# All K/V work first, four tiles worked together at the start, and a PSUM slot of its own for norms and path counts

## The chip, the cores and the metric

The kernel runs on the eight cores of one Trainium2 chip. Each core works on its own two batches of the input, and the cores don't talk to each other. The time is that of the slowest core, in microseconds (us). A core has a matrix engine (PE, with its weight loads as PEld), a vector engine (DVE), a scalar engine (ACT), GpSimd (POOL) and a sync engine (SP); here SP and POOL mainly issue DMAs. Each engine runs its instructions in the order in which the program gives them to it, and engines wait for each other by semaphores. TensorE's granted clock has two levels, 2.4 GHz (1.00 in the profile) and 1.2 GHz (0.50).

## The reference

A transformer layer with linear attention beside a tree-shaped feed-forward part, both on the same normalised input, for 16 batches of 2048 rows and a width of 1024:

```python
xn = layernorm(x)
q, k, v = feature(xn @ Wq.T + bq), feature(xn @ Wk.T + bk), xn @ Wv.T + bv   # 16 heads of 64; feature(x) = x + 1 if x > 0 else exp(x)
kv, k_sum = einsum('bhnd,bhnm->bhdm', k, v), k.sum(axis=2)                  # over all 2048 rows of a batch
attn = (einsum('bhnd,bhdm->bhnm', q, kv) / max(q . k_sum, 1e-6)) @ Wo.T + bo
logits = xn @ W_in.T + b_in                       # 8 trees of 255 nodes
# from the root, a node's sign picks the left or the right child, 7 times; dmap is 1 on the 8 nodes of the path
ffn = (silu(logits) * dmap) @ W_out.T
out = x + attn + ffn
```

Because of kv and k_sum, no output row of a batch can be made before all its rows have been through K and V.

## The kernel before, in words

A core has 32 tiles of 128 rows, 16 for each batch (TPB). For each batch the kernel runs two stages.

**The K/V stage** goes tile by tile. DVE and ACT make the layer norm (`ln`), two tiles ahead. PE transposes the normalised tile (`transpose_xn`, 8 transposes; ACT copies it to `s_xnt`), and it stays there for the second stage, in four buffers of four tiles. PE projects K and V (`stage_k` and `stage_v`, 16 matmuls of 512 columns each, L276 and L300). DVE and ACT form phi(K) (`stage_phik`) and ACT copies V (`stage_vcopy`). After the next tile's K, PE adds phi(K)'V of the tile into PSUM (`stage_kv`, 16 small matmuls, L324). The order on PE in a tile is K of t, kv of t-1, transposes of t+1, V of t.

**The second stage** goes in four groups of 512 rows (NG). `q_pair` makes phi(Q) in four pairs (L387), `n_mm` the norms (two matmuls each, L407), which ACT turns into reciprocals (`n_act`: Ln and Exp) and DVE multiplies in (`n_mul`). `l_mm` makes the logits of tree p (16 matmuls, L437); DVE takes the decisions (`l_dec`), PE counts the agreement with each node's path (`c_mm`, two matmuls, L466), ACT makes the SiLU (`l_silu`) and DVE masks it (`c_mask`, L476). Then for each of the four tiles `o_attn` (L487) and `o_ffn` (L498) add up 48 matmuls, and `o_add` adds x and stores.

In group 0 of a batch, DVE first zeroes and fills two small matrices from the kv sums (`stage_bd`, L340 to L360): `s_kb` for the norms and `s_bd`, block diagonal. PE transposes the latter, and in the loop over p multiplies it into Wo (L595), so that Wo is replaced by a product of this batch (ACT copies it back into `s_wo`). Wo is therefore loaded again for batch 1, after the last `o_attn` of batch 0.

PSUM is four slots of two banks. In the K/V stage slot 0 is K's, 1 V's, 2 the transposes', 3 the kv sums'. In the second stage all results take slots from one ring of four (`take`), and a slot comes free as a whole (`slot_free`). All loads of x, in three buffers, and all stores go through SP's queue; the weights go through POOL's in the order Wk and Wv (eight chunks each), Wo, Wq, Win, Wout, all at the start. The core of the ring:

```python
        s = take()
        em.wait("T", ev_win, slot_free[s])
```

Of the kernel before, what the change touches and what calls it, by code (L numbers as in the profile page):

```python
# [129 lines left out]

# [551 lines left out]
```

How the kernel before makes its waits and increments, by code:

```python
    def wait(self, e, *evs):  # L64
        for ev in evs:
            if ev is None:
                continue
            s, v = ev
            if v <= self.seen[e][s]:
                continue
            self.eng[e].wait_ge(self.sems[s], v)
            self.seen[e][s] = v
# [1 line left out]
    def sig(self, inst, s, k=1):  # L74
        self.cnt[s] += k
        inst.then_inc(self.sems[s], k)
        return (s, self.cnt[s])
```

## Time and profile before

| | |
|---|---|
| runs shown | 1049.04, 1048.99, 1048.43 us (median 1048.99) |
| profiled execution | 1049.5 us, span of its slowest core 1048.5 us |
| spans of the eight cores | 1043.8 to 1048.5 us, granted clock 0.984 to 0.989 |
| PE busy | 982.1 us (94% of the span) |
| DVE busy | 461.6 us (44%) |
| ACT busy | 341.3 us (33%) |
| DMA | 71.47 MB moved, mean 68 GB/s |

The profile is that of one execution. The busy times are sums over the span, and the stages have different limits, so they say which engine is loaded most and not where the time is lost. PE's busy time counts a matmul as long as it lasts from end to end, and matmuls overlap, so a busy PE can still run at its lower clock.

### The profile page before, as it was taken

The page shows a single profiled execution, that of the slowest core. Times are in us where ns is not written, and L with a number is a line of the kernel's source. Part 1 is how long each engine was busy: PE and PEld are TensorE (multiplying, and loading weights), DVE is VectorE, ACT ScalarE, POOL GpSimd, SP SyncE. Part 2 cuts the span into 40 slices and gives each one's busy share as a digit, 9 for nine tenths or more (in the row PEclk, how much of TensorE's full clock was granted, in tenths as well). Part 3 has the DMA queues.
Part 4 walks back from the last instruction along what each step waited for, and adds up shares of the span by engine and source line. Part 5 has one row for each costly group of instructions (what it writes and reads, how often), then busy time and mean ns, then how long its engine had stood idle before and what let it go on. Part 6 is the DMA issues. An engine that isn't in the chain of part 4 may idle for free.

```text
span 1048.5 us, 13091 instructions; the slowest of 8 cores (1043.8 to 1048.5 us)
## 1 busy us (share of the span) xinstructions
PE 982.1 (94%) x5104; PEld 447.8 (43%) x5104; DVE 461.6 (44%) x652; ACT 341.3 (33%) x448; POOL 13.5 (1%) x25
## 2 busy tenths in 40 slices
PE   1699998999999999999969999989999999999998
PEld 0244443444444444444424444434444444444443
DVE  2256655641561263065125566465136306514621
ACT  1144443630540262063004444455125206303410
POOL 4000000000000000000000000000000000000000
PEclk9899998999999999999989999989999999999999
DMA  9999930003101200210273222100220031022011
GB/s 184 182 196 207 194 97 1 1 1 104 57 1 62 100 1 21 101 40 2 80 164 100 79 61 65 36 1 1 65 97 1 21 100 41 1 81 81 1 41 61
DMA packets 23436, 71.47 MB, mean 68 GB/s; under 512 B 2384, under 2 KB 2512, under 8 KB 23376
## 3 DMA queue, kind: packets, MB, share of 16 engines
q1 hardware_dynamic: 14848, 51.76, 15.1%
q0 software_dynamic: 8528, 18.88, 11.6%
q8 instruction: 42, 0.69, 0.3%
q14 instruction: 18, 0.15, 0.0%
HBM read 72.73 MB, written 16.78 MB: 85 GB/s over the span
## 4 chain that ended last, share of the span: by engine, by line
PE 85%; DMA 6%; DVE 3%; ACT 3%; issue 1%; POOL 1%; ACTq 0%; DVEq 0%; SPq 0%; POOLq 0%
PE p L498 20%; PE p L437 19%; PE p L387 11%; PE p L300 10%; PE p L276 10%; PE p L487 9%; DMA s_wv<-wvt 3%; PE p L466 2%; DMA s_x<-x 2%; PE p L249 1%; PE p L407 1%; DMA y<-s_x 1%; PE p L324 1%; DVE s_phi L425 1%; ACT s_msk L416 1%
## 5 line engine op out<-in xcount | busy, mean ns | idle before, releaser
L437 PE MATMUL p<-s_xnt,s_win 128*128 128x512 bf16 x1024 | 231.4, 379 | 8.2 <-ACT s_msk L457 8.2
L498 PE MATMUL p<-s_wout,s_msk 128*128 128x512 bf16 x1024 | 226.2, 379 | 0.0
L437 PEld LDWEIGHTS p<-s_xnt,s_win 128*128 128x128 bf16 x1024 | 99.8, 98 | 130.4 <-issue 11.5
L498 PEld LDWEIGHTS p<-s_wout,s_msk 128*128 128x128 bf16 x1024 | 100.2, 98 | 120.6
L507 DVE TENSOR_TENSOR s_x<-p,s_x 128x1024 f32<-128x1024 f32 x32 | 39.2, 1224 | 245.0 <-PE p L498 245.0
L276 PE MATMUL p<-s_wk,s_xnt 128*128 128x512 bf16 x512 | 122.4, 393 | 17.7 <-DVE s_x L507 10.1
L392 ACT ACTIVATE s_phi<-p,s_bcol 128x512 bf16<-128x512 f32 x64 | 43.7, 683 | 289.0 <-PE p L387 289.0
L300 PE MATMUL p<-s_wv,s_xnt 128*128 128x512 bf16 x512 | 119.4, 385 | 7.1 <-DMA s_wv<-wvt 7.1
L387 PE MATMUL p<-s_xnt,s_wq 128*128 128x512 bf16 x512 | 119.6, 390 | 1.3 <-DVE s_msk L360 1.3
L476 DVE SCALAR_TENSOR_TENSOR s_msk<-p,s_thr,s_msk 128x512 bf16<-128x512 f32 x128 | 90.1, 745 | 69.4 <-PE p L466 64.5
L487 PE MATMUL p<-s_wo,s_phi 128*128 128x512 bf16 x512 | 116.0, 379 | 1.7 <-ACT s_wo L612 1.7
L276 PEld LDWEIGHTS p<-s_wk,s_xnt 128*128 128x128 bf16 x512 | 51.2, 100 | 84.2 <-issue 28.0
L454 ACT ACTIVATE s_msk<-p,s_bcol 127x512 bf16<-127x512 f32 x64 | 44.0, 687 | 116.9 <-DVE s_dec L448 115.9
L387 PEld LDWEIGHTS p<-s_xnt,s_wq 128*128 128x128 bf16 x512 | 50.9, 100 | 66.4 <-issue 9.7
L487 PEld LDWEIGHTS p<-s_wo,s_phi 128*128 128x128 bf16 x512 | 50.0, 98 | 62.6 <-issue 2.7
L300 PEld LDWEIGHTS p<-s_wv,s_xnt 128*128 128x128 bf16 x512 | 49.0, 99 | 63.0 <-issue 11.7
L290 DVE SCALAR_TENSOR_TENSOR s_msk<-s_phi,s_msk 128x1024 bf16<-128x1024 bf16 x32 | 39.2, 1226 | 57.4 <-ACT s_phi L288 57.4
L254 ACT COPY s_xnt<-p 128x1024 bf16<-128x1024 bf16 x32 | 32.4, 1012 | 92.3 <-PE p L249 92.3
L285 DVE TENSOR_TENSOR s_msk<-p,s_phi 128x1024 f32<-128x1024 f32 x32 | 39.2, 1224 | 32.5 <-PE p L276 32.4
L425 DVE SCALAR_TENSOR_TENSOR s_phi<-s_msk,s_phi 128x1024 bf16<-128x1024 f32 x32 | 39.2, 1225 | 27.9 <-ACT s_msk L419 27.9
L396 DVE SCALAR_TENSOR_TENSOR s_phi<-p,s_bq,s_phi 128x512 bf16<-128x512 f32 x64 | 48.1, 751 | 6.8 <-DVE s_phi L394 0.2
L309 ACT CAST s_msk<-p 128x1024 bf16<-128x1024 f32 x32 | 32.4, 1012 | 55.0 <-PE p L300 55.0
(52 smaller groups left out, 545.0 us busy)
## 6 DMA issues: line engine op xcount, KB each, us to landing
s_x<-x SPq DMA_DIRECT2D x64, 512.0 KB, 3.8
y<-s_x SPq DMA_DIRECT2D x32, 512.0 KB, 2.7
s_wo<-wot POOLq DMA_DIRECT2D x2, 2048.0 KB, 35.5
s_win<-wint POOLq DMA_DIRECT2D x1, 4096.0 KB, 92.5
s_wout<-woutt POOLq DMA_DIRECT2D x1, 4096.0 KB, 124.8
s_wk<-wkt POOLq DMA_DIRECT2D x8, 256.0 KB, 15.2
s_wv<-wvt POOLq DMA_DIRECT2D x8, 256.0 KB, 29.6
s_wq<-wqt POOLq DMA_DIRECT2D x1, 2048.0 KB, 61.6
```

Source lines behind the costliest of these rows:

```text
L276: i = T.matmul(pp[0][:, 512 * half:512 * (half + 1)], s_xnt[g][:, 512 * c + 128 * q:512 * c + 128 * (q + 1)], s_wk[:, 1024 * c + 512 * hal ...
L285: e = em.sig(V.tensor_tensor(s_kf, pp[0], s_bk1, ALU.add), "sv")
L300: i = T.matmul(pp[1][:, 512 * half:512 * (half + 1)], s_xnt[g][:, 512 * c + 128 * q:512 * c + 128 * (q + 1)], s_wv[:, 1024 * c + 512 * hal ...
L387: i = T.matmul(pt, s_wq[:, 1024 * c + 128 * j:1024 * c + 128 * (j + 1)], s_xnt[g][:, 512 * c:512 * (c + 1)], start=(c == 0), stop=(c == 7))
L392: e = em.sig(S.activation(ph, pt, AF.Exp, bias=s_bcol[:, j:j + 1]), "ss")
L396: e = em.sig(V.scalar_tensor_tensor(ph, pt, s_bq1[:, j:j + 1], ph, ALU.add, ALU.max), "sv")
L425: e = em.sig(V.scalar_tensor_tensor(ph, rn, 1.0 / EPS_AT, ph, ALU.min, ALU.mult), "sv")
L437: i = T.matmul(pp[s][:, 512 * ab:512 * (ab + 1)], s_win[:, 2048 * c + c0:2048 * c + c0 + 128], s_xnt[g][:, 512 * c:512 * (c + 1)], start=( ...
L454: e = em.sig(S.activation(s_msk[0:127, 1024 * p:1024 * p + 512], pp[s][0:127, 0:512], AF.Silu, bias=s_bcol[0:127, 8 + 2 * p:9 + 2 * p]), "ss")
L476: e = em.sig(V.scalar_tensor_tensor(m, pp[s][:, 512 * ab:512 * (ab + 1)], s_thr[:, ab:ab + 1], m, ALU.is_ge, ALU.mult), "sv")
L487: i = T.matmul(pp[s][:, 512 * half:512 * (half + 1)], s_phi[:, 512 * j + 128 * i_:512 * j + 128 * (i_ + 1)], s_wo[:, 1024 * j + 512 * half ...
L498: i = T.matmul(pp[s][:, 512 * half:512 * (half + 1)], s_msk[:, 512 * n + 128 * i_:512 * n + 128 * (i_ + 1)], s_wout[:, 1024 * n + 512 * ha ...
```

## The change

The stages are reordered: the K/V stage runs over all 32 tiles of both batches (`s_xnt` has eight buffers), and then come the eight groups of both batches. `s_wout` takes the place of Wk and Wv, and is loaded after the last V.

The first four tiles (NF) have buffers of their own, in the room of weights that are loaded later. Their x loads are the first in SP's queue, the transposes' identity comes through ACT's queue, POOL's chunks wait for the first x tile, and the next three x tiles wait for the last K chunk. PE works K chunks 0 to 3 of the four tiles, then chunks 4 to 7, and V in the same way, each tile in its own slot (`proj`, in which the two halves of a chunk follow each other). Wo, Wq and Win are loaded after the four kv's.

The kv sums are copied out of PSUM by ACT (`kv_save`), POOL zeroes the small matrices (`zero_kv`) and DVE fills them (`kb_ops`, `bd_ops`). For batch 0 this, and the 16 matmuls that replace Wo (`m_half`), happen during batch 1's K/V tiles; for batch 1 the fill happens in group 0 of batch 0, the transposes in group 1 and the matmuls in the first group of batch 1.

In the second stage the ring has three slots, for Q, logits, builds and outputs. Norms (`n_mm`) and counts (`c_mm`) take slot 3, one after the other. A slot's two banks are freed apart (`bank_free`). SiLU covers 128 rows in all trees but the first, so that the memsets of row 127 go, except one. The diff, cut to its core:

```diff
+    s_kvw = sb("s_kvw", 16384, BF16)
     s_wq = sb("s_wq", 8192, BF16)
     s_wo = sb("s_wo", 8192, BF16)
     s_win = sb("s_win", 16384, BF16)
-    s_wout = sb("s_wout", 16384, BF16)
-    s_xnt = [sb(f"s_xnt{g}", 4096, BF16) for g in range(NG)]
+    s_xnt = [sb(f"s_xnt{g}", 4096, BF16) for g in range(NB * NG)]
     s_x = [sb(f"s_x{i}", D, F32) for i in range(3)]
...
-    def load_x(s, t):
-        i = s % 3
+    def load_first(t):
+        d = Y.dma_start(out=f_x[t], in_=x_d[128 * t:128 * (t + 1), :])
+        x_at[t] = (f_x[t], None, em.sig(d, f"sf{t}", 16))
+
+    def load_x(s):
+
+        if s >= 2 * NT:
+            return
+        i = (s - NF) % 3
+        t = s % NT
         em.wait("Y", x_free[i])
         d = Y.dma_start(out=s_x[i], in_=x_d[128 * t:128 * (t + 1), :])
-        x_at[s] = (i, em.sig(d, f"sx{i}", 16))
-
...
-    load_x(0, 0)
-    for dst, src in ((s_ident, ident_d), (s_path, path_d), (s_thr, thr_d),
-                     (s_bcol, bcol_d)):
-        i = Y.dma_start(out=dst, in_=src)
-        ev_c = em.sig(i, "sc", 16)
-    load_x(1, 1)
+        x_at[s] = (s_x[i], i, em.sig(d, f"sx{i}", 16))
...
+    load_first(0)
+    ev_id = em.sig(S.dma_start(out=s_ident, in_=ident_d), "sid", 16)
+    for t in range(1, NF):
+        load_first(t)
+    i = Y.dma_start(out=s_bk1, in_=bass.AP(tensor=bk_d.tensor, offset=bk_d.offset,
+                                           ap=[[0, 128], [1, D]]))
+    ev_bk = em.sig(i, "sbk", 16)
-    load_x(2, 2)
+    for dst, src in ((s_path, path_d), (s_thr, thr_d), (s_bcol, bcol_d)):
+        ev_c = load_c(dst, src)
...
     ev_wk, ev_wv = [], []
+    em.wait("G", x_at[0][2])
...
-    ev_wo = load_w(s_wo, wo_d, "swo", 8, D)
-    ev_wq = load_w(s_wq, wq_d, "swq", 8, D)
-    ev_win = load_w(s_win, win_d, "swin", 8, 2048)
-    ev_wout = load_w(s_wout, wout_d, "swout", 16, D)
+    em.wait("Y", ev_wk[7])
+    for s in range(NF, NF + 3):
+        load_x(s)
...
+    def proj(t, s, s_w, evs, chunks):
+
+        g, q = t // 4, t % 4
+        em.wait("T", xnt_ev[t])
+        if chunks[0] == 0:
+            wait_slot(s)
+        for c in chunks:
+            em.wait("T", evs[c])
+            for half in range(2):
+                i = T.matmul(pp[s][:, 512 * half:512 * (half + 1)],
                              s_xnt[g][:, 512 * c + 128 * q:512 * c + 128 * (q + 1)],
+                             s_w[:, 1024 * c + 512 * half:1024 * c + 512 * (half + 1)],
...
+    def kv_save(b):
+        src = pp[3].rearrange("p (b r) -> p b r", b=2)[:, :, 0:264].rearrange(
+            "p b (j m) -> p b j m", j=4)[:, :, :, 0:65]
+        em.wait("S", kv_done[b], kvs_free[0])
+        e = em.sig(S.copy(s_kvs.rearrange("p (b j m) -> p b j m", b=2, j=4), src), "ss")
+        free_slot(3, e)
+        return e
+
+    kvs_free = [None]
+    kvs3 = s_kvs.rearrange("p (j m) -> p j m", j=8)
+
+    def zero_kv(b):
+        em.wait("G", zero_after[b])
+        G.memset(s_kb[b], 0.0)
+        return em.sig(G.memset(s_bd[b], 0.0), "sg", 1)
...
+    def m_half(b, j, half, bank, ev):
+
+        em.wait("T", ev, bank_free[bank], ev_wo)
+        pt = pp[bank // 2][:, 512 * (bank % 2):512 * (bank % 2 + 1)]
+        w = s_wo[:, 1024 * j + 512 * half:1024 * j + 512 * (half + 1)]
+        e = em.sig(T.matmul(pt, s_bd[b][:, 128 * j:128 * (j + 1)], w, start=True, stop=True),
+                   "st")
+        em.wait("S", e)
+        m_ev[j] = em.sig(S.copy(w, pt), "ss")
+        bank_free[bank] = m_ev[j]
+
...
     def take():
-        s = ring[0] % 4
+        s = ring[0] % 3
         ring[0] += 1
         return s
...
+    def n_mm(b, pr):
+        wait_slot(3)
+        em.wait("T", ev_kb[b])
         for h in range(2):
             j = 2 * pr + h
             em.wait("T", phi_ev[j])
-            i = T.matmul(pp[s][:, 512 * h:512 * (h + 1)], s_kb[:, 128 * j:128 * (j + 1)],
+            i = T.matmul(pp[3][:, 512 * h:512 * (h + 1)], s_kb[b][:, 128 * j:128 * (j + 1)],
                          s_phi[:, 512 * j:512 * (j + 1)], start=True, stop=True)
...
     def c_mm(p, ev_dec):
-        s = take()
-        em.wait("T", slot_free[s], ev_dec)
+        wait_slot(3)
+        em.wait("T", ev_dec)
         for ab in range(2):
-            i = T.matmul(pp[s][:, 512 * ab:512 * (ab + 1)], s_path[:, 128 * ab:128 * (ab + 1)],
+            i = T.matmul(pp[3][:, 512 * ab:512 * (ab + 1)], s_path[:, 128 * ab:128 * (ab + 1)],
...
+    def c_mask(p, ev, ev_silu):
...
+        free_slot(3, e)
...
+    ln_stats(0)
+    for t in range(1, NF):
+        ln_stats(t)
+        ln_apply(t - 1)
+    ln_apply(NF - 1)
+    em.wait("V", ev_bk)
+    ev_bk1 = em.sig(V.tensor_scalar(s_bk1, s_bk1, 1.0, None, ALU.add), "sv")
+    em.wait("V", ev_c)
+    ev_bq1 = em.sig(V.tensor_scalar(s_bq1, s_bcol[:, 0:8], 1.0, None, ALU.add), "sv")
+    lo, hi = range(0, 4), range(4, 8)
+    for pair in ((0, 1), (2, 3)):
+        for t in pair:
+            transpose_xn(t, 2 * t)
+        for t in pair:
+            proj(t, t, s_wk, ev_wk, lo)
+    ev_e = {}
+    for t in range(NF):
+        ev_e[t] = phik_add(t, t, proj(t, t, s_wk, ev_wk, hi))
+        if t > 0:
+            phik_max(t - 1, ev_e[t - 1])
+    phik_max(NF - 1, ev_e[NF - 1])
+    for t in range(NF):
+        proj(t, t, s_wv, ev_wv, lo)
+    for t in range(NF):
+        stage_vcopy(t, t, proj(t, t, s_wv, ev_wv, hi))
+    for t in (NF, NF + 1):
+        ln_stats(t)
+        ln_apply(t)
+    transpose_xn(NF, 4)
...
+    for t in range(NF, NT):
+        ev_k = proj(t, 0, s_wk, ev_wk, range(8))
+        for r in (range(NF) if t == NF else [t - 1]):
+            stage_kv(r)
+        if t == NF:
+            em.wait("G", kv_done[0], xn_ev[3], e_free[("f", 0)], e_free[("f", 1)])
+            ev_wo = load_w(s_wo, wo_d, "swo", 8)
+            ev_wq = load_w(s_wq, wq_d, "swq", 8)
+            ev_win = load_w(s_win, win_d, "swin", 8)
+            ev_zero = zero_kv(0)
+        if t == TPB:
+            ev_kvs = kv_save(0)
+        r = t - TPB - 4
+        if 0 <= r < 8:
+            m_half(0, r, 0, 5, ev_bdt)
+        if t + 1 < NT:
+            transpose_xn(t + 1, 4)
+        ev_v = proj(t, 1, s_wv, ev_wv, range(8))
+        if 0 <= r < 8:
+            m_half(0, r, 1, 5, ev_bdt)
+        phik_max(t, phik_add(t, 0, ev_k))
+        stage_vcopy(t, 1, ev_v)
+        if t + 2 < NT:
+            ln_stats(t + 2)
+            ln_apply(t + 2)
+        if t == TPB + 1:
+            ev_kb[0] = kb_ops(0, ev_kvs, ev_zero)
+        if t == TPB + 2:
+            ev_bd = bd_ops(0)
+        if t == TPB + 3:
+            ev_bdt = bd_transpose(0, 5, ev_bd)
+    em.wait("G", ev_v)
+    ev_wout = load_w(s_wout, wout_d, "swout", 16)
+    zero_after[1] = xnt_ev[NT - 1]
+    em.wait("G", ev_bd, ev_bdt)
+    ev_zero = zero_kv(1)
+
+
...
+            first_g = G_ == 0
+            build_m = b > 0 and g == 0
             q_pair(G_, 0)
-            if g == 0:
-                stage_kv(t0 + TPB - 1, ev_ones)
-                ev_kb, ev_bd = stage_bd(b)
+            if first_g:
+                stage_kv(NT - 1)
+                ev_kvs = kv_save(1)
             q_pair(G_, 1)
-            n0 = n_mm(0, ev_kb)
-            n_mul(0, n_act(0, *n0))
+            if G_ == 1:
+                s = take()
+                wait_slot(s)
+                ev_bdt = bd_transpose(1, 2 * s, ev_bd)
...
+                if first_g and p == 1:
+                    ev_kb[1] = kb_ops(1, ev_kvs, ev_zero)
+                if first_g and p == 2:
+                    ev_bd = bd_ops(1)
+                if build_m:
+                    s = take()
+                    wait_slot(s)
+                    for half in range(2):
+                        m_half(1, p, half, 2 * s + half, ev_bdt)
...
+                if b == 0 and g == NG - 1 and i_ == 3:
                     em.wait("G", ev_attn)
+                    ev_wo = load_w(s_wo, wo_d, "swo", 8)
+                o_add(t, s, o_ffn(i_, s, mask_ev))
```

## Rows read from the trace of the kernel before

**Rows 1.** Span and mean granted TensorE clock of the cores, the slowest one.

```profile
core 5: 1048.5 us, clock 0.984
```

**Rows 2.** Windows of core 5: busy us of each engine, granted clock, DMA share, GB/s.

```profile
core 5: us, PE busy (x) PEld busy (x) DVE busy (x) ACT busy (x) POOL busy (x), PEclk, DMA share, GB/s
...
32.00:42.66 10.66, 3.52 (x16) 0.93 (x14) 3.85 (x5) 2.10 (x2) 0.00 (x0) 0.79 1.08 172
42.66:47.00 4.34, 4.34 (x11) 1.58 (x12) 0.00 (x0) 0.25 (x1) 0.00 (x0) 0.50 1.05 169
...
56.00:164.60 108.60, 108.60 (x775) 52.81 (x774) 62.52 (x80) 48.07 (x67) 0.00 (x0) 1.00 0.81 161
...
266.40:356.00 89.60, 88.23 (x410) 39.83 (x408) 36.84 (x52) 26.53 (x34) 0.00 (x0) 1.00 0.13 48
...
535.20:548.00 12.80, 2.69 (x8) 0.87 (x7) 3.44 (x5) 0.50 (x2) 0.00 (x0) 0.69 1.02 216
```

**Rows 3.** Chain that ended last, in order: start us, us, engine, line.

```profile
71.09 3.45 PE p L276 x16
...
157.24 3.45 PE p L276 x16
...
164.63 3.45 PE p L387 x16
...
266.41 6.91 PE p L387 x32
...
356.00 6.91 PE p L387 x32
...
673.35 3.45 PE p L387 x16
...
1036.94 6.92 PE p L498 x32
```

**Rows 4.** Timeline, PE: start us, us, instruction, in brackets idle before it.

```profile
174.82 1.01 PE L407 MATMUL p<-s_phi,s_kb 128*128 128x512 bf16 x2 [2.81 <-DVE s_msk L351]
176.47 6.11 PE L387 MATMUL p<-s_xnt,s_wq 128*128 128x512 bf16 x16 [0.63 <-DVE s_msk L360]
...
290.65 3.61 PE L437 MATMUL p<-s_xnt,s_win 128*128 128x512 bf16 x16 [1.37 <-ACT s_msk L457]
...
545.73 5.79 PE L276 MATMUL p<-s_wk,s_xnt 128*128 128x512 bf16 x16 [10.11 <-DVE s_x L507]
```

**Rows 5.** Waits: total us, times, longest us.

```profile
PE p L437 <- ACT s_msk L457: 8.2, 6, 1.4
```

**Rows 6.** Timeline of the start, first uses of x0 and of weight chunks.

```profile
12.62 0.21 DVE L212 TENSOR_SCALAR s_bq<-s_bcol 128x8 f32<-128x8 f32 x1 [11.36 <-DMA s_bcol<-bcol]
...
14.42 0.29 ACT L229 ACTIVATE s_rs<-s_mv,s_cns 128x1 f32<-128x1 f32 x1 [12.08 <-DVE s_mv L227]
...
18.55 1.86 PE L276 MATMUL p<-s_wk,s_xnt 128*128 128x512 bf16 x4 [1.35 <-ACT s_xnt L254]
...
42.66 4.00 PE L300 MATMUL p<-s_wv,s_xnt 128*128 128x512 bf16 x9 [1.27 <-DMA s_wv<-wvt]
```

**Rows 7.** DMA from 28.3 to 42.66 us.

```profile
DMA packets 1333, 2.63 MB, mean 183 GB/s; under 512 B 149, under 2 KB 149, under 8 KB 1333
```

**Rows 8.** Timeline of group 1's logits: decision, mask and next count matmuls.

```profile
298.76 1.41 DVE L476 SCALAR_TENSOR_TENSOR s_msk<-p,s_thr,s_msk 128x512 bf16<-128x512 f32 x2 [1.06 <-PE p L466]
...
300.83 0.75 DVE L448 TENSOR_SCALAR s_dec<-p,s_bcol 128x512 bf16<-128x512 f32 x1
...
301.87 0.59 PE L466 MATMUL p<-s_dec,s_path 128*128 128x512 bf16 x2
```

**Rows 9.** DMA issues, KB, us to landing: Wo's reload (528 to 553 us), Win, Wout.

```profile
s_wo<-wot POOLq DMA_DIRECT2D x1, 2048.0 KB, 23.9
...
s_win<-wint POOLq DMA_DIRECT2D x1, 4096.0 KB, 92.5
s_wout<-woutt POOLq DMA_DIRECT2D x1, 4096.0 KB, 124.8
```

**Rows 10.** Groups by line: busy us, mean ns, idle before.

```profile
L309 ACT CAST s_msk<-p 128x1024 bf16<-128x1024 f32 x32 | 32.4, 1012 | 55.0 <-PE p L300 55.0
```

More of the change, by code:

```diff
@@ L256, in transpose_xn @@
         e = em.sig(i, "ss")
-        slot_free[slot] = e
+        bank_free[bank] = e
         xnt_ev[t] = e
-    def s_vh(k):
-        return s_v[k].rearrange("p (h j) -> p h j", h=NH)
-    phik_free = [None, None]
-    v_free = [None, None]
-    kv_in = {}
-    kv_done = [None] * NB
-    kf_free = [None]
-    def stage_k(t):
-        g, q = (t % TPB) // 4, t % 4
-        em.wait("T", xnt_ev[t], slot_free[0])
-        for half in range(2):
-            for c in range(8):
-                em.wait("T", ev_wk[c])
-                i = T.matmul(pp[0][:, 512 * half:512 * (half + 1)],
+    phik_free = {}
@@ L294, in stage_v @@
-    def stage_v(t):
-        g, q = (t % TPB) // 4, t % 4
-        em.wait("T", slot_free[1])
-        for half in range(2):
-            for c in range(8):
-                em.wait("T", ev_wv[c])
-                i = T.matmul(pp[1][:, 512 * half:512 * (half + 1)],
-                             s_xnt[g][:, 512 * c + 128 * q:512 * c + 128 * (q + 1)],
-                             s_wv[:, 1024 * c + 512 * half:1024 * c + 512 * (half + 1)],
-                             start=(c == 0), stop=(c == 7))
-        return em.sig(i, "st")
@@ new lines, in phik_add, with phik_max @@
+    def phik_add(t, s, ev_k):
+        kf, eb, phik, kkf, ke, kp = phik_bufs(t)
+        em.wait("V", ev_k, ev_bk1, kf_free.get(kkf))
+        e = em.sig(V.tensor_tensor(kf, pp[s], s_bk1, ALU.add), "sv")
+        free_slot(s, e)
+        em.wait("S", e, ev_cns, e_free.get(ke))
+        return em.sig(S.activation(eb, kf, AF.Exp, bias=s_cns[:, 2:3]), "ss")
+    def phik_max(t, ev_e):
+        kf, eb, phik, kkf, ke, kp = phik_bufs(t)
+        em.wait("V", ev_e, phik_free.get(kp))
+        e = em.sig(V.scalar_tensor_tensor(phik, eb, 1.0, kf, ALU.min, ALU.max), "sv")
+        kf_free[kkf] = e
+        e_free[ke] = e
+        pk_ev[t] = e
@@ new lines, in build_nc @@
+    for t in (NF, NF + 1):
+        ln_stats(t)
+        ln_apply(t)
+    transpose_xn(NF, 4)
+    ev_kb = [None] * NB
+    zero_after = [None] * NB
+    todo = [(j, half) for j in range(8) for half in range(2)]
+    for t in range(NF, NT):
[29 more added lines that the diff above has]
+            ev_bdt = bd_transpose(0, 5, ev_bd)
@@ L563, in build_nc @@
+            n_mul(0, n_act(0, n_mm(b, 0)))
             q_pair(G_, 2)
-            n1 = n_mm(1, ev_kb)
-            n_mul(1, n_act(1, *n1))
+            n_mul(1, n_act(1, n_mm(b, 1)))
             q_pair(G_, 3)
-            if g == 0:
-                s = take()
-                em.wait("T", slot_free[s], ev_bd)
-                for j in range(8):
-                    i = T.transpose(ppb[s][:, 128 * j:128 * (j + 1)],
-                                    s_bd[:, 128 * j:128 * (j + 1)], s_ident)
-                e = em.sig(i, "st")
-                em.wait("V", e)
-                ev_bdt = em.sig(V.tensor_copy(s_bdt, ppb[s][:, 0:1024]), "sv")
-                slot_free[s] = ev_bdt
@@ L588, in build_nc @@
                     L[p] = l_mm(G_, p)
-                    cs, ce = c_mm(p - 1, dec[p - 1])
-                if g == 0:
-                    s = take()
-                    em.wait("T", slot_free[s], ev_bdt, ev_wo)
-                    for half in range(2):
-                        i = T.matmul(pp[s][:, 512 * half:512 * (half + 1)],
-                                     s_bdt[:, 128 * p:128 * (p + 1)],
-                                     s_wo[:, 1024 * p + 512 * half:1024 * p + 512 * (half + 1)],
-                                     start=True, stop=True)
-                    ev_bdt_use = em.sig(i, "st")
-                if g == 0 or 2 <= p <= 5:
-                    em.wait("V", ev_bdt_use)
-                    V.memset(s_msk[96:128, 1024 * p:1024 * p + 512], 1.0 if p == 0 else 0.0)
+                    ce = c_mm(p - 1, dec[p - 1])
+                if first_g and p == 0:
+                    em.wait("V", phik_free[("s", 0)])
+                    V.memset(s_msk[96:128, 0:512], 1.0)
                 dec[p] = l_dec(p, *L[p])
@@ L617, in build_nc @@
                 t = t0 + 4 * g + i_
-                nxt = last_g and b + 1 < NB
                 s = take()
```

333 lines of the change are left out of this document (148 added, 185 removed).

## The prediction

> **What bounds the kernel now.** I read the cores first: all eight lie within half a per cent and the slowest, core 5, has a granted clock of 0.984 [rows 1], so the time is TensorE's or something that TensorE waits for. The stretches come next. In the steady part of the K/V stage PE is busy for the whole window at a granted clock of 1.00, and in a steady group of the second stage for 88.2 of 89.6 us [rows 2]. The other three windows are different: around the last V chunk the clock is 0.79 and then 0.50, and at the change of batch PE is busy for 2.7 of 12.8 us [rows 2].
>
> The chain of waits, in order of time, then gives a ledger [rows 3]. A K/V tile takes (157.24 - 71.09)/11 = 7.83 us. It is two times 16 matmuls of 3.45 us, and 0.93 us for 8 transposes and 16 small kv matmuls; I split that 0.5 and 0.4. A steady group takes 356.00 - 266.41 = 89.59 us. By these two the span comes apart as follows:
> - First K/V stage: ends at 164.63, and 16 tiles are 125.3, so 39.3 us are lost at the start.
> - First group of a batch: 266.41 - 164.63 = 101.8 us. Its work is 88.2, 16 build matmuls (3.45), 8 transposes (0.5) and the last kv (0.4): 92.6. So 9.2 us are lost, and in batch 1 as much (1043.86 - 673.35 - 3 x 89.59 = 101.7).
> - Change of batch: the groups of batch 0 end at 266.41 + 3 x 89.59 = 535.2; batch 1's K/V stage ends at 673.35, and less 125.3 that is a start at 548.1. Lost: 12.9 us.
> - A steady group loses 1.37 us at one place, six times, 8.2 in all [rows 5].
> - The tail after the last matmul is 1048.5 - 1043.9 = 4.6 us.
>
> 39.3 + 9.2 + 9.1 + 12.9 + 8.2 = 78.7 us are lost; the rest is work that the change keeps. So the question for each edit is which of these losses it removes and what it puts there. The profiled execution took 1049.5 us, 1.0 more than its span and 0.5 more than the median of the runs.
>
> **1. Change of batch (-12.9).** There PE waits 10.1 us for an addition in DVE's queue, which stands behind a layer norm that waits for x, and then 16 matmuls take 5.79 instead of 3.45 us [rows 4]. In the changed kernel no K/V work, no bias load and no layer norm lies between the batches; the next group's Q projection needs only xT, which stays in eight tiles, and Wq. What is left is the reload of Wo. It is issued at the same point (after the last o_attn) and is now wanted by batch 1's build matmuls, not before o_ffn (6.9 us), four q_pairs (13.8), l_mm(0) (3.45) and four n_mm (1.7), 25.9 us later. The reload took 23.9 us beside other loads [rows 9]. So it is hidden, by 2 us; if not, what is late is the first build matmul. The x loads and y stores keep their queue and order. -12.9, bound below by +8 if Wo lands ten microseconds later.
>
> **2. First group of each batch (-15.9).** In before PE stands 2.81 and 0.63 us while DVE zeroes and fills the small matrices, and the next 16 matmuls take 6.11 us at the lower clock [rows 4]. In the changed kernel batch 0's matrices are made by DVE and POOL about 100 us before their use, and batch 1's during group 0. DVE has room: a pass of p is 3.88 us on PE (an l_mm of 3.45 and two count matmuls), of which decision and mask, 0.75 and 1.41 [rows 8], take 2.2. So this loss goes for batch 0; I leave 0.5 for its new copies on ACT and DVE. In batch 1 the build matmuls now take slots of a ring of three: the second build needs the slot of l_mm(0), whose SiLU comes behind n_act(3) and a table load, the same wait that costs 1.37 us today, and l_mm(2) needs the first build's ACT copies. I take 2.0 (0 to 5, the upper end being the 2.8 that group 0 loses today behind its first stalls, and as much of room). 2.5 instead of 18.4: -15.9.
>
> **3. The steady wait in l_mm(2) (-7.9).** Today l_mm(2) takes the slot of l_mm(0) and waits 1.37 us for its SiLU [rows 4]. With norms and counts out of the ring, l_mm(2) takes q_pair(3)'s slot, long free, and l_mm(3) is the first to need l_mm(0)'s, a whole l_mm later. In return every c_mm waits for the mask before it, in their one slot. A mask starts at 298.76, takes 1.41 and a gap of 0.16, and the next c_mm starts at 301.87 [rows 8]: 1.5 us of room. At p = 1 the mask waits for the late SiLU, and I count 0.4 us of room there. The n_mm's before each other have about 1.9. So 8.2 goes down to some 0.3; bounds 0 and 4 (half of it comes back).
>
> **4. Batch 0's build moves into the K/V stage (+1.0).** The 16 matmuls and 8 transposes are work either way. ACT now has a copy behind V's last matmul and ahead of the Exp, so phi(K) of that tile is ready about 3.6 us after V ends, and kv wants it 3.67 us after: eight tiles with no room. I take 1.0; bounds 0 and 2.5. POOL's zeroing and the weights' loads have 100 us and more. Wout, 4 MB, is loaded only after the last V: it took 124.8 - 92.5 + 0.9, some 33 us behind Win [rows 9], and o_ffn wants it after 49.6 us (4 q_pairs, 8 l_mm, 11 short pairs, o_attn). Hidden by 16 us.
>
> The edits that I cost at nothing: the memsets that go are DVE's, which has room in each p; `proj` interleaves the two halves as o_ffn does, whose 32 matmuls take 6.92, the same 0.216 each [rows 3]; banks freed apart only come free earlier.
>
> **5. The start (-10.5).** Before: x0 is used only when all constants are there, at 12.6 us; the V chunks end with nine matmuls at 42.66, and one tile is done then [rows 6]. In tile pitches its fourth tile is done at 39.3 + 31.3 = 70.7. After: four x tiles are queued first on SP, the first waits for no constants, and POOL's chunks wait for x0. DMA is the limit either way: its busy share is 1.08 and 1.05 around the last V chunks [rows 2], and 1333 packets, 149 of them small, moved in the last 14.4 us before 42.66 [rows 7], so a tile of 128 packets costs 1.55. By the last V chunk seven x tiles have been asked for and not five, less some Wo packets that are no longer behind: I take 44 us (42.7 to 46). Both K and V of four tiles are 128 matmuls of 0.216 us. Their order on PE is: K chunks 0 to 3 of tiles 0 and 1 (the fourth chunk at some 19 us: four chunks and four tiles of SP in turn, 8 x 1.55 from about 6 us on), of 2 and 3, K chunks 4 to 7 of all four, the same for V. The last V chunk leaves 26 matmuls, 5.6 us: V ends at 50. From PE's side: 16 matmuls by 23.6, two transposes and a copy to 26, 112 x 0.216 more: 50 too.
>
> Then comes a new wait, the one I think easy to overlook. Tile 4's layer norm stands in ACT's queue behind the four V copies. From the end of V: a copy of 1.0 [rows 10], from Ln to the first K matmul 18.55 - 14.42 = 4.1 [rows 6], and 1.2 because ACT's transposed copy stands behind tile 5's Ln and Exp, for which DVE's statistics come only after tile 4's apply. That is 6.4 us without matmuls, but for 8 transposes, and behind it the lower clock costs 2.6 (2.3 and 2.7 in the two 16-matmul rows that follow an idle PE [rows 4]). So tile 4's K starts in effect at 59.0, and three more kv's add 1.2: 60.2 instead of 70.7, -10.5. Bounds: V ends at 48.3, no loss of clock: -14.8; V ends at 58: -2.5.
>
> Today's V chunks, one matmul every 1.4 us, run into a granted clock of 0.79 and then 0.50 [rows 2]. A rule of the Trainium skill speaks against the change here: "TensorE: Matmul & The Clock Gate", section "Loop structure matters more than you think", has it that a loop whose matmuls each wait for a DMA leaves the engine at its lower clock. In that stretch the trace agrees. By the rule the four tiles would be worked at the lower clock too, and the sum would be that of the first rival; by the rows it is the sum below.
>
> Sum: -12.9 - 15.9 - 7.9 + 1.0 - 10.5 = -46.2. Span 1048.5 - 46.2 = 1002.3, with the 1.0 around it 1003.3; the shown runs lie 0.5 lower: 1003.
>
> **The rivals.**
> - The start stays at the lower clock. Today's single V matmuls between chunks ended in a clock of 0.50, 1.2 GHz. With four tiles there are eight matmuls per chunk, 1.7 us at full clock, so PE is the busier side; but V chunks 2 and 3 may be waited for with K done. One fall of the clock costs 5 us, all 112 matmuls at half rate 20: 1008 to 1023, middle 1015. Chance 0.13.
> - Everything at the good end: V ends at 48.3, the clock holds over the pause, batch 1's build waits for nothing: 1003 - 1.7 - 2.6 - 2.5 - 1.0 = 995. For it: each wait is short. Chance 0.13.
> - The Wo reload lands late, so the change of batch still costs: up to 10 us, with the clock's loss behind it: 1010. Against it: fewer loads beside it. Chance 0.06.
> - The other side: the one slot for norms and counts serialises. Seven or eight c_mm per group, 64 in all; each waits by as much as its mask ends later than 1.5 us after today's. 0.26 us late costs 17 us (1020); from 46/64 = 0.72 us late, which is a mask ending 2.2 us later than now, the change is no gain, beyond it a loss. Against it: DVE is idle for 1.06 us ahead of the mask [rows 8]. Chance 0.06, half of that beyond the point.
>
> **The numbers.** The forecast case has 0.62 and its own range is 998 to 1009. With the good end and Wo inside, and the cold start and the slot left out for the most part, 995 to 1013 leaves about 0.18 out. 0.2% is 2 us, about what a measurement can tell from no change. Only the slot case comes near 1049: faster 0.96, same 0.01, slower 0.03.
>
> **What would show it.** Right: a start of the steady K/V pitch near 59 us after a pause of about 6; 7.83 us per tile up to about 283; no pause at the change of batch; eight groups of 88.3, the fifth some 5.9 longer; no wait of l_mm for a SiLU. Wrong: c_mm waiting for masks in every p, a granted clock of 0.50 for more than 12 us in the first 60, K/V tiles above 8.5 us where the build runs, or PE waiting for Wo or Wout.

## The result: 1025.2 us, and the profile after

The changed kernel takes 1025.21 us (median of 4 runs, 1024.83 to 1025.75) against 1048.98 of the kernel before: a ratio of 0.9775 (95% interval 0.9758 to 0.9792). That is 24 us faster, where 46 were forecast, and outside the range of 995 to 1013. The profiled execution has a span of 1024.0 us on its slowest core. All medians and comparisons below leave disturbed executions out.

The cores, to be held against [rows 1]:

```profile
core 2: 1024.0 us, clock 0.993
```

The chain of waits, in order of time (start us, us, engine, line), to be held against [rows 3]:

```profile
169.59 6.91 PE p L310 x32
177.42 6.91 PE p L310 x32
...
198.98 1.16 ACT s_phi L327
205.39 5.07 PE p L310 x16
211.25 1.16 ACT s_phi L327
...
221.83 1.16 ACT s_phi L327
...
309.29 3.45 PE p L453 x16
...
574.40 6.91 PE p L453 x32
...
662.46 6.91 PE p L453 x32
...
1012.87 6.92 PE p L567 x32
```

K and V, one line now (L310), go by in 7.83 us a tile up to about 189 us, exactly as before. Then ACT's Exp (L327) appears in the chain once per tile, and the tiles come every 10.6 us (211.25 to 221.83), or 12.3 where the clock fell in between (198.98 to 211.25). The first group begins at 309.29 us, not at the forecast 283. Between group 3 and group 4, at 662.46, the next Q projection follows without a gap.

The windows (busy us of each engine, granted clock, DMA share, GB/s), to be held against [rows 2]:

```profile
67.77:189.00 121.23, 121.23 (x865) 59.29 (x864) 73.03 (x96) 56.44 (x79) 4.50 (x5) 1.00 0.64 135
189.00:283.00 94.00, 75.45 (x509) 35.60 (x507) 41.34 (x55) 37.58 (x60) 0.00 (x0) 0.96 0.15 45
...
309.30:397.83 88.53, 88.53 (x425) 40.15 (x424) 37.35 (x54) 28.15 (x36) 2.99 (x3) 1.00 0.42 84
...
574.40:662.46 88.06, 88.06 (x409) 39.91 (x408) 34.81 (x48) 26.87 (x34) 0.87 (x1) 1.00 0.16 51
662.46:755.60 93.14, 91.83 (x425) 41.37 (x424) 34.90 (x48) 34.98 (x50) 0.00 (x0) 1.00 0.26 66
```

So nearly the whole miss lies in one stage. From 189 to 283 us, where batch 0's build stands among the K/V tiles, PE is busy for 75.45 of 94.00 us and the clock is 0.96. The groups are what was forecast or better: 88.06 us in the steady ones, 88.53 in the first, 93.14 in the one with batch 1's build.

By the steps of the prediction, with the change against before in us:

| step | forecast | measured | worked out from |
|---|---|---|---|
| 1 change of batch | -12.9 | -12.9 | no gap at 662.46 |
| 2 first groups | -15.9 | -16.7 | 397.83 - 309.30 - 88.06 - 0.4 = 0.1 lost, 755.60 - 662.46 - 88.06 - 3.45 = 1.6 lost, where 18.4 were |
| 3 steady groups | -7.9 | -9.2 | six times 89.59 - 88.06 |
| 4 build among K/V tiles | +1.0 | +21.9 | 18.55 idle (17.6 in the eight build tiles and 0.9 ahead of the first build matmul, by the waits below), and two falls of the clock, 5.07 and 5.14 in place of 3.45 in the chain of waits, 3.3 together |
| 5 start | -10.5 | -6.9 | tile 4's K in effect at 62.65 (below), + 1.2, where 70.7 was |
| sum | -46.2 | -23.8 | the tail is 0.4 shorter as well; span 1048.5 to 1024.0, -24.5. The 0.3 left: the 18.4 of step 2 was taken against 88.2 us of work per group, the 1.7 against 88.06 |

What a build tile looks like, by the timeline (start us, us, instruction, in brackets the engine's idle time before it). The tile's V ends at 198.0:

```profile
198.03 0.38 PE L425 MATMUL p<-s_wo,s_phi 128*128 128x512 bf16 x1
198.50 0.59 ACT L428 CAST s_wo<-p 128x512 bf16<-128x512 f32 x1 [2.62 <-PE p L425]
198.98 1.15 ACT L327 ACTIVATE s_phi<-s_msk,s_cns 128x1024 bf16<-128x1024 f32 x1
200.23 1.23 DVE L332 SCALAR_TENSOR_TENSOR s_msk<-s_phi,s_msk 128x1024 bf16<-128x1024 bf16 x1 [5.44 <-ACT s_phi L327]
201.38 0.69 DVE L249 BATCH_NORM_STATS2 s_st<-s_x 128x6 f32<-128x512 f32 x1
201.79 0.44 PE L358 MATMUL p<-s_msk 128*64 128x65 bf16 x16
...
203.76 0.81 DVE L266 TENSOR_SCALAR s_xn<-s_x,s_mv,s_rs 128x1024 bf16<-128x1024 f32 x1 [0.79 <-ACT s_rs L257]
...
204.72 0.67 PE L281 MATMUL p<-s_ident,s_xn 128*128 128x128 bf16 x8 [2.16 <-DVE s_xn L266]
```

Read it as one line of dominoes. The second half's build matmul can only come after V. ACT's copy of it (L428) stands in ACT's queue ahead of the tile's Exp (L327), although that tile's phi(K) has long had its input. The Exp is late, so DVE's max (L332) is late. Behind the max in DVE's queue stand the statistics (L249) and, after ACT's Ln and Exp, the apply (L266) of the tile two ahead. And PE reaches that tile's transposes (L281) after K and kv, 2.16 us too early. kv (L358) itself waits for nothing.

The waits (total us, times, longest us) show the same as a sum; in the first line one of the nine is at the start and took 2.77. The other three belong to the builds: batch 0's first matmul waits for its small matrix, one build of batch 1 for the SiLU of a logits tree (L526), and one l_mm (L503) for the copies of batch 1's build. No wait of l_mm for a SiLU is left, to be held against [rows 5]:

```profile
PE p L281 <- DVE s_xn L266: 20.4, 9, 2.8
PE p L425 <- ACT s_msk L526: 0.9, 1, 0.9
PE p L425 <- DVE s_phi L416: 0.9, 1, 0.9
PE p L503 <- ACT s_wo L428: 0.4, 1, 0.4
```

The start, by the timeline, to be held against [rows 6]:

```profile
3.19 0.53 SPq L198 DMA_DIRECT2D s_phi<-bk  x1
3.77 1.49 SPq L202 DMA_DIRECT2D s_bv<-bv  x2
...
7.16 0.69 DVE L249 BATCH_NORM_STATS2 s_st<-s_wq 128x6 f32<-128x512 f32 x1 [5.46 <-DMA s_wq<-x]
...
23.96 4.12 PE L310 MATMUL p<-s_kvw,s_xnt 128*128 128x512 bf16 x10 [2.24 <-DMA s_kvw<-wkt]
...
29.77 24.33 PE L310 MATMUL p<-s_kvw,s_xnt 128*128 128x512 bf16 x112 [0.80 <-ACT s_xnt L286]
...
56.88 0.61 PE L281 MATMUL p<-s_ident,s_xn 128*128 128x128 bf16 x8 [2.77 <-DVE s_xn L266]
...
59.86 6.23 PE L310 MATMUL p<-s_kvw,s_xnt 128*128 128x512 bf16 x16 [2.37 <-ACT s_xnt L286]
```

K chunk 3 is used at 23.96, where the forecast had 19; this is the slowest core, and over the eight cores the first use lies between 20.1 and 24.0, with a median of 22.2. The first two lines are the loads of the biases bk and bv, spread over the partitions (512 and 256 KB), which SP issues right behind the four x tiles. From 29.77 to 54.1 PE runs 112 matmuls without a gap at 0.217 us each. Then come the forecast pause (54.1 to 59.86, 5.7 us; forecast 6.4) and 16 matmuls at the low clock (6.23 instead of 3.45 us, 2.8; forecast 2.6). Tile 4 starts in effect at 59.86 + 2.78 = 62.65.

### The profile page after: what moved, and what is told of

It reads as the page before. It is cut to its first block, busy times and chain, and to the rows that moved or that the text cites. A ratio compares the mean times of both kernels' runs of the same rounds, so it can differ in the third digit from the quotient of the medians.

```text
span 1024.0 us, 13108 instructions; the slowest of 8 cores (1020.7 to 1024.0 us)
## 1 busy us (share of the span) xinstructions
PE 975.1 (95%) x5104; PEld 448.0 (44%) x5104; DVE 435.4 (43%) x600; ACT 345.5 (34%) x466; POOL 18.2 (2%) x29
## 4 chain that ended last, share of the span: by engine, by line
PE 91%; DVE 2%; issue 2%; DMA 2%; ACT 2%; POOL 0%; DVEq 0%; ACTq 0%; POOLq 0%
PE p L567 22%; PE p L503 21%; PE p L310 20%; PE p L453 11%; PE p L556 11%; PE p L535 3%; PE p L281 2%; DMA s_kvw<-wkt 1%; PE p L473 1%; ACT s_phi L327 1%; PE p L358 1%; DVE s_xn L266 1%; DVE s_st L249 1%; DMA s_wq<-x 1%; DVE s_st L250 1%
## 5 line engine op out<-in xcount | busy, mean ns | idle before, releaser
L310 PE MATMUL p<-s_kvw,s_xnt 128*128 128x512 bf16 x1024 | 237.0, 389 | 9.5 <-DMA s_kvw<-wkt 6.3
L503 PE MATMUL p<-s_xnt,s_win 128*128 128x512 bf16 x1024 | 231.4, 379 | 0.4 <-ACT s_wo L428 0.4
L567 PE MATMUL p<-s_kvw,s_msk 128*128 128x512 bf16 x1024 | 226.2, 379 | 0.0
L310 PEld LDWEIGHTS p<-s_kvw,s_xnt 128*128 128x128 bf16 x1024 | 100.4, 100 | 131.1 <-issue 22.8
L503 PEld LDWEIGHTS p<-s_xnt,s_win 128*128 128x128 bf16 x1024 | 100.1, 98 | 121.4 <-issue 0.8
L567 PEld LDWEIGHTS p<-s_kvw,s_msk 128*128 128x128 bf16 x1024 | 100.2, 98 | 120.8
L453 PE MATMUL p<-s_xnt,s_wq 128*128 128x512 bf16 x512 | 114.6, 379 | 0.0
L522 ACT ACTIVATE s_msk<-p,s_bcol 128x512 bf16<-128x512 f32 (+1 forms) x64 | 44.0, 688 | 96.6 <-DVE s_xn L514 95.6
L332 DVE SCALAR_TENSOR_TENSOR s_msk<-s_phi,s_msk 128x1024 bf16<-128x1024 bf16 x28 | 34.3, 1226 | 81.0 <-ACT s_phi L327 81.0
L514 DVE TENSOR_SCALAR s_xn<-p,s_bcol 128x512 bf16<-128x512 f32 x64 | 47.9, 748 | 13.1 <-PE p L503 13.0
L526 ACT ACTIVATE s_msk<-p,s_bcol 128x512 bf16<-128x512 f32 x64 | 44.0, 687 | 7.1 <-PE p L503 7.0
L324 DVE TENSOR_TENSOR s_msk<-p,s_phi 128x1024 f32<-128x1024 f32 x28 | 34.2, 1222 | 16.5 <-PE p L310 16.4
L482 ACT ACTIVATE s_msk<-p,s_cns 128x1024 f32<-128x1024 f32 x32 | 35.5, 1110 | 12.5 <-PE p L473 12.4
```

The lines of the kernel that those rows point to most:

```text
L310: i = T.matmul(pp[s][:, 512 * half:512 * (half + 1)], s_xnt[g][:, 512 * c + 128 * q:512 * c + 128 * (q + 1)], s_w[:, 1024 * c + 512 * half ...
L453: i = T.matmul(pt, s_wq[:, 1024 * c + 128 * j:1024 * c + 128 * (j + 1)], s_xnt[G_][:, 512 * c:512 * (c + 1)], start=(c == 0), stop=(c == 7))
L503: i = T.matmul(pp[s][:, 512 * ab:512 * (ab + 1)], s_win[:, 2048 * c + c0:2048 * c + c0 + 128], s_xnt[G_][:, 512 * c:512 * (c + 1)], start= ...
L514: return em.sig(V.tensor_scalar(s_dec[p % 2], pp[s][:, 0:512], s_bcol[:, 8 + 2 * p:9 + 2 * p], 0.0, ALU.add, ALU.is_gt), "sv")
L522: e = em.sig(S.activation(s_msk[0:r, 1024 * p:1024 * p + 512], pp[s][0:r, 0:512], AF.Silu, bias=s_bcol[0:r, 8 + 2 * p:9 + 2 * p]), "ss")
L526: e = em.sig(S.activation(s_msk[:, 1024 * p + 512:1024 * p + 1024], pp[s][:, 512:1024], AF.Silu, bias=s_bcol[:, 9 + 2 * p:10 + 2 * p]), "ss")
```

## The experiments

They ran in two sets, each with its own runs of the kernel before, whose median there is 1050.6 and 1051.0 us, where it was 1049.0 beside the changed kernel. So each has its ratio to the kernel before; for a difference to the changed kernel by the ratios I take the difference of the ratios times 1049.0. The last column is the plain difference of the medians to 1025.21. The two ways are 2 to 3 us apart, and the traces side with the plain one: from the first Q projection to the end the changed kernel takes 714.8 to 714.9 us on every core of its profiled execution, and every experiment that changes nothing there takes 714.8 to 715.1. What a stage gained is therefore read from the plain column.

| kernel | median, us | ratio to before (95% interval) | against the changed kernel, by the ratios | plain |
|---|---|---|---|---|
| changed kernel | 1025.21 | 0.9775 (0.9758 to 0.9792) | | |
| ACT's copy behind the Exp | 1003.46 | 0.9548 (0.9532 to 0.9565) | -23.8 us | -21.8 us |
| norm ahead of phi(K) | 1002.94 | 0.9545 (0.9528 to 0.9561) | -24.1 us | -22.3 us |
| build between the Q pairs | 1006.85 | 0.9577 (0.9554 to 0.9600) | -20.8 us | -18.4 us |
| tile 4's norm early | 1017.44 | 0.9681 (0.9664 to 0.9698) | -9.9 us | -7.8 us |
| one ring of four | 1037.29 | 0.9867 (0.9852 to 0.9882) | +9.7 us | +12.1 us |
| two tiles first | 1034.67 | 0.9836 (0.9821 to 0.9852) | +6.4 us | +9.5 us |
| chunks at once | 1025.24 | 0.9751 (0.9730 to 0.9771) | -2.5 us, the intervals overlap | 0.0 us |
| both repairs | 996.86 | 0.9481 (0.9461 to 0.9501) | -30.8 us | -28.4 us |

**1. ACT's copy behind the Exp.** PE's order and all the work stay; one copy per tile changes its place in ACT's queue.

```diff
-        if 0 <= r < 8:
-            m_half(0, r, 1, 5, ev_bdt)
         phik_max(t, phik_add(t, 0, ev_k))
         stage_vcopy(t, 1, ev_v)
+        if 0 <= r < 8:
+            m_half(0, r, 1, 5, ev_bdt)
```

> Theory: the eight build tiles of the K/V stage cost 21 us because ACT's copy of the second build half stands ahead of the tile's Exp and has to wait for the end of V, so that phi(K)'s max, tile t+2's norm behind it on DVE, and PE's transposes of t+2 all come late. Here only that copy moves behind the Exp and the V copy on ACT; PE's order is as it was. The pauses of 2.16 us ahead of the transposes go, with the two falls of the clock: 1003 to 1007 us. Rival: ACT has too much to do in these tiles, or the builds cost what they cost wherever the copy stands: 1022 to 1026.

Measured: a median of 1003.46 us, 21.8 us less by the plain times. Its timeline, one build tile:

```profile
204.88 1.16 ACT L327 ACTIVATE s_phi<-s_msk,s_cns 128x1024 bf16<-128x1024 f32 x1
...
207.14 0.38 PE L425 MATMUL p<-s_wo,s_phi 128*128 128x512 bf16 x1
...
208.30 0.59 ACT L428 CAST s_wo<-p 128x512 bf16<-128x512 f32 x1
...
209.67 0.81 DVE L266 TENSOR_SCALAR s_xn<-s_x,s_mv,s_rs 128x1024 bf16<-128x1024 f32 x1 [0.79 <-ACT s_rs L257]
...
211.50 0.61 PE L281 MATMUL p<-s_ident,s_xn 128*128 128x128 bf16 x8
```

The Exp now runs while PE is still at V. The copy is in nobody's way, the apply ends at 210.5 and the transposes start at 211.50 with no idle time before them. From 189 to 260 us PE is busy for 70.04 of 71.00 us at a clock of 1.00. ACT does as much as before in these tiles, so the rival, ACT's load, falls.

**2. The norm ahead of phi(K).** Here the copy stays where it was in the way of the Exp, and the norm is taken out from behind it.

```diff
             ev_zero = zero_kv(0)
+        if t + 2 < NT:
+            ln_stats(t + 2)
+            ln_apply(t + 2)
         if t == TPB:
...
         stage_vcopy(t, 1, ev_v)
-        if t + 2 < NT:
-            ln_stats(t + 2)
-            ln_apply(t + 2)
```

> The copy stays ahead of the Exp, but the norm of tile t+2 is put ahead of phi(K) of tile t in DVE's and ACT's order, so that it no longer stands behind the late max. Theory (PE waits for the norm and for nothing else of the late chain): the pauses ahead of the transposes go, kv has some tenths of room left, 1004 to 1009 us. Rival (it is kv that is held up by the late phi(K), and the wait ahead of the transposes only shows it): 1020 or more.

Measured: a median of 1002.94 us, 22.3 us less by the plain times. What is left of the late Exp is this, in the waits of PE:

```profile
PE p L358 <- DVE s_msk L332: 0.2, 1, 0.2
```

That is kv's wait for phi(K), one of 0.2 us. So the late Exp by itself is all but free: the forecast had that right. It cost 22 us by what stood behind it on DVE.

**3. Batch 0's build between the Q pairs of group 0.**

```diff
-        if 0 <= r < 8:
-            m_half(0, r, 0, 5, ev_bdt)
...
             q_pair(G_, 0)
             if first_g:
                 stage_kv(NT - 1)
                 ev_kvs = kv_save(1)
+                build0((0, 1, 2))
             q_pair(G_, 1)
+            if first_g:
+                build0((3, 4, 5))
...
             q_pair(G_, 2)
+            if first_g:
+                build0((6, 7))
```

> Batch 0's 16 build matmuls leave the K/V stage and stand between the first three Q pairs of group 0. Theory: the K/V tiles go back to 7.83 us each (21 us less), and the builds wait for ACT's Exp and copies by 2 to 6 us in group 0: 1006 to 1010. Rival (the builds cost by ACT's load, which is as high here: two Exp and six copies per pair against 4.8 us of PE): 1015 or more.

Measured: a median of 1006.85 us, 18.4 less by the plain times, about the 21.9 of step 4 less the 3.8 of the waits below. From 180 to 290 us PE is busy for 108.8 of 110.0 us. In group 0 the builds and the next Q pair wait for DVE's phi(Q), 3.8 us together:

```profile
PE p L425 <- DVE s_phi L462: 2.3, 2, 1.3
PE p L453 <- DVE s_phi L462: 1.5, 1, 1.5
```

So the build is cheap in either place. What cost was one queue's order.

**4. Tile 4's norm early.**

```diff
+    for t in (NF, NF + 1):
+        ln_stats(t)
+        ln_apply(t)
     for t in range(NF):
+        if t == NF - 1:
+            transpose_xn(NF, 0)
         stage_vcopy(t, t, proj(t, t, s_wv, ev_wv, hi))
-    for t in (NF, NF + 1):
-        ln_stats(t)
-        ln_apply(t)
-    transpose_xn(NF, 4)
```

> At the start, the norms of tiles 4 and 5 go ahead of the last V chunks on ACT and DVE, and the transposes of tile 4 ahead of tile 3's last V matmuls on PE. Theory: the pause of 5.75 us after the last V goes, and the low clock behind it (6.23 instead of 3.45 us): 1016 to 1018 us. Rival: x of tile 4 comes too late for that, and the pause only moves: 1023 to 1026. Between: the pause goes and the clock still falls: 1019.

Measured: a median of 1017.44 us, 7.8 less by the plain times. The timeline of PE:

```profile
29.74 22.61 PE L310 MATMUL p<-s_kvw,s_xnt 128*128 128x512 bf16 x101 [0.80 <-ACT s_xnt L286]
52.18 0.61 PE L281 MATMUL p<-s_ident,s_xn 128*128 128x128 bf16 x8
52.63 5.49 PE L310 MATMUL p<-s_kvw,s_xnt 128*128 128x512 bf16 x24
```

The transposes stand inside the V matmuls, and the last line runs from tile 3's V into tile 4's K (24 matmuls) without a pause. The granted clock is 1.00 from 47 to 60 us. The pause of the forecast was real and was no necessity.

**5. One ring of four.** Norms and counts take slots from the common ring again.

```diff
     def take():
-        s = ring[0] % 3
+        s = ring[0] % 4
...
     def c_mm(p, ev_dec):
-        wait_slot(3)
+        s = take()
+        wait_slot(s)
```

> Undoes one part of the change: norms and counts take their slots from a ring of four again, the banks still freed apart. Theory (the slot of their own is worth the wait of l_mm(2), 1.37 us per steady group, and the same in most of the first groups): 8 to 12 us slower than the changed kernel, 1033 to 1037. Rival (it was something else, such as the memsets that went, that shortened the groups from 89.6 to 88.05 us): within 2 us of 1025.

Measured: a median of 1037.29 us, 12.1 more by the plain times, just above the upper end of the forecast. The wait of l_mm for the SiLU is back, in seven of the eight groups:

```profile
PE p L504 <- ACT s_msk L527: 9.6, 7, 1.4
```

A steady group takes 89.59 us again (490.50 to 580.09 in its chain of waits), as before the change, although the memsets are gone; so they are worth nothing that shows. The first group of batch 0 pays more, 91.2 instead of 88.5 us, the one with batch 1's build nothing. Step 3 is shown by this, size and place.

**6. Two tiles first.** NF is 2, and the other two go the way of the later tiles.

```diff
-NF = 4
+NF = 2
...
-    for pair in ((0, 1), (2, 3)):
+    for pair in ((0, 1),):
```

> Two tiles instead of four are worked together while the weight chunks land. Theory: PE then waits for V's chunks, two tiles end at 45 us, with the pause and the low clock the third starts in effect near 53.7, where the changed kernel has that point at 62.65 - 15.7 = 47.0: some 7 us slower, 1032. Rival (loads set the start, and the number of tiles in hand changes nothing): 1025.

Measured: a median of 1034.67 us, 9.5 more by the plain times. The timeline of PE:

```profile
19.67 6.01 PE L310 MATMUL p<-s_kvw,s_xnt 128*128 128x512 bf16 x16 [0.31 <-DMA s_kvw<-wkt]
...
43.31 4.42 PE L310 MATMUL p<-s_kvw,s_xnt 128*128 128x512 bf16 x10 [0.24 <-DMA s_kvw<-wvt]
...
53.48 6.17 PE L310 MATMUL p<-s_kvw,s_xnt 128*128 128x512 bf16 x16 [2.48 <-ACT s_xnt L286]
```

With two x tiles fewer ahead of them, K chunk 3 is used at 19.67 us and not at 23.96; over the eight cores the medians are 19.9 and 22.2. The last V chunk's ten matmuls end at 47.7, the third tile starts at 53.48 and at the low clock again. In effect that is 56.2, against 62.65 - 15.7 = 47.0 in the changed kernel: 9 us later, as the plain times say. Over the eight cores the first Q projection starts 7.9 us later by the median (316.0 and 308.1). So four tiles in hand are worth some 8 to 9 us over two, and what they cost is a later K chunk 3.

**7. Chunks at once.** POOL's wait for the first x tile goes.

```diff
     ev_wk, ev_wv = [], []
-    em.wait("G", x_at[0][2])
```

> POOL's weight chunks no longer wait for the first x tile. My forecast put K chunk 3 at 19 us and it was used at 23.96. Theory (the late chunks come from the wait of 7 us for x0): chunk 3 lands 2 to 4 us earlier, and as PE is busy from there to the last V, V ends as much earlier: 1021 to 1023 us. Rival (the bandwidth is shared and x comes as much later as the chunks come earlier): 1024 to 1027.

Measured: a ratio of 0.9751 against 0.9775, intervals overlapping, and plain medians of 1025.24 and 1025.21; no gain is shown. The timeline of PE:

```profile
22.57 2.32 PE L309 MATMUL p<-s_kvw,s_xnt 128*128 128x512 bf16 x10 [0.36 <-DMA s_kvw<-wkt]
...
46.05 0.59 PE L309 MATMUL p<-s_kvw,s_xnt 128*128 128x512 bf16 x2 [1.18 <-DMA s_kvw<-wvt]
47.26 5.77 PE L309 MATMUL p<-s_kvw,s_xnt 128*128 128x512 bf16 x25 [0.61 <-DMA s_kvw<-wvt]
```

On this core K chunk 3 is used 1.4 us earlier than on the changed kernel's slowest core, but that is within what cores differ by: over the eight cores the medians are 22.1 and 22.2. K chunk 0 lands 4.8 us earlier by the median (11.5 and 16.3), the fourth x tile 3.7 later (15.95 and 12.25), and chunk 3 as before (21.9 and 22.1). V's last chunks come so late that PE now waits for them (1.18 and 0.61 us), and V ends at 53.0, where on the changed kernel's cores it ended between 50.2 and 54.1. So the rival has it: what one queue gains the other loses. The Trainium skill, "DMA: Bandwidth & Descriptors", section "Issuing engines are not separate DMA queues", has it that transfers of all issuing engines run on the same DMA engines and interleave. The trace agrees here: chunk 3 came 2.3 us earlier by the median when two x tiles of SP's queue went (experiment 6), and 0.1 when only POOL's order changed.

**8. Both repairs**, experiments 1 and 4 in one kernel.

> The two repairs together: ACT's build copy behind the Exp, and the norms of tiles 4 and 5 ahead of the last V. If they are independent, 1025.2 - 21.5 - 7.8 = 996 us (994 to 998). Rival (the start's time goes into waits of the next tiles): 1001 or more.

Measured: a median of 996.86 us, a ratio of 0.9481 (0.9461 to 0.9501), 28.4 less than the changed kernel by the plain times. The sum of the two alone is 29.5; the 1.2 us between them is less than these runs can tell. PE's waits of 1 us and more in all:

```profile
PE p L281 <- DVE s_win L266: 12.6, 2, 11.4
PE p L310 <- DMA s_kvw<-wkt: 5.6, 4, 3.6
PE p L425 <- DVE s_phi L416: 1.0, 1, 1.0
```

The first line is mostly the time until the first tile has been loaded and normalised, the second the K chunks. It is faster than the kernel before and the changed one. Its span of 993.6 us lies near the good end of the forecast, 995, but not for the forecast's reasons: there the pause of the start stayed, and here it is gone.

## Why the prediction was wrong, point by point

**The step that failed is 4.** It said: "ACT now has a copy behind V's last matmul and ahead of the Exp, so phi(K) of that tile is ready about 3.6 us after V ends, and kv wants it 3.67 us after: eight tiles with no room. I take 1.0; bounds 0 and 2.5." The wait was named, and its first consumer was right: kv waits for nothing in these tiles. But the list of who is late next stopped at kv. On DVE the max is followed by the norm of the tile two ahead, and PE wants that norm's transposes right after kv, so the same lateness comes back on PE some 3 us later through another door. Measured: 2.16 to 2.48 us per tile, eight times, 17.6 together, and the low clock twice behind it, 3.3; with the 0.9 of the first build matmul, which is no part of this chain, 21.9 us in all. The prediction's own sign of being wrong, K/V tiles above 8.5 us where the build runs, came with 10.6. Experiments 1 and 2 show it from both sides: with the copy out of the Exp's way, or with the norm out from behind the max, the waits are gone. PE's order is the same in both as in the changed kernel, so the place of the build on PE isn't the cause, and experiment 3 shows that the work itself isn't. All bounds of the forecast were bounds of the wrong consumer, so its range had no room for it. That experiment 1, with this step repaired, comes to 1003.46 where the forecast said 1003 is partly luck: the start was taken 3.6 us too good, and steps 2 and 3 together 2.1 too bad.

**Step 5 was right in its mechanism and too good in size**: -6.9 and not -10.5. The pause of 6.4 us was 5.7, the low clock behind it 2.8 (2.6). The term that was mis-sized is V's end, 54.1 and not 50. From 29.77 us on PE is the limit, as the second of the two sums had it, but its start was too early: K chunk 3 was put at 19 us and used at 23.96 (median of the cores 22.2). Experiment 7 shows that POOL's wait for x0 is not the reason, and the x tiles of SP were in the forecast's count ("four chunks and four tiles of SP in turn"). What it left out are bk and bv, which SP issues right behind these tiles. They fill 128 and twice 64 partitions, as many rows as two x tiles; by the forecast's own 1.55 us a tile that is 3.1 us, and 19 would have become 22.1. This is an estimate, as no run takes them out of the way. Why the slowest core was 1.8 us later still isn't shown; its x0 landed at 7.06 us, the other cores' from 4.8 on. The last V chunk landed at 47.1, not at 44, and that didn't matter.

**The first rival, a start at the low clock**, did not happen. At 17 to 28 us, where three pairs of matmuls wait for a chunk each and ten follow, they are slow: the ten take 4.12 us, 0.41 each. But 112 matmuls from 29.77 on take 0.217 us each. The Trainium skill, "TensorE: Matmul & The Clock Gate", section "Loop structure matters more than you think", speaks of a long DMA wait between every matmul. The trace agrees in the chunk-by-chunk stretch, where the waits are 0.8 to 2.4 us, and for the four tiles the case doesn't arise: the 112 matmuls wait for no chunk. The price of this rival was not borne out either: a fall of the clock was put at 5 us, and the three on this core took 1.6 to 2.8 us (5.07, 5.14 and 6.23 in place of 3.45).

**The steps 1, 2 and 3 held.** The change of batch costs nothing; PE has no wait for Wo or Wout. The first groups lose 1.7 us, where 2.5 were forecast, and the 1.6 of batch 1's build are the waits for l_mm(0)'s SiLU and the build's copies that the prediction described. The steady groups won 1.53 each. The rival on the other side, the one slot that serialises, has no trace: no c_mm waits for a mask. That the steady wait went by the slots, and the memsets have no part in it, experiment 5 shows.

Open: why only two of the eight pauses were followed by a fall of the clock; the eight cores had two or three falls each, and not all behind the same pauses. Open too: what sets the time of K chunk 3, for which there is the estimate above and no run.

## What to carry to other kernels

When an instruction is put ahead of another in an in-order queue, follow the delay through every queue that it enters until it meets slack larger than itself; the first consumer that has room proves nothing for those behind it. Extra work that waits for the end of a stage belongs behind everything in its queue that the next stage needs, and the cheapest repair of a pause is often the order in which one engine's list is written. A new slot is worth what the wait for the old one was: 1.37 us a steady group here (1.53 measured), found in the list of waits beforehand.
